# A fused attention and expert block: expert pieces of the whole call instead of two groups, and a smaller causal mask

### What is the reference?

```python
x = rms_norm(hidden_states, ln_in_w)
mixed = jnp.where(vm, x @ v_qkv, x @ l_qkv)
q, k, v = ...
ctx = sdpa(q, k, v, causal=True)
hidden_states = residual + jnp.where(vm, ctx @ v_dense, ctx @ l_dense)
ci = rms_norm(hidden_states, ln_post_cross_w)
cctx = sdpa(heads(ci @ cq_w), ck, cv, causal=False)
hidden_states = hidden_states + cctx @ cdense_w
mi = rms_norm(hidden_states, ln_post_attn_w)
v_out = silu(mi @ v_gate) * (mi @ v_up) @ v_down
l_out = silu(mi @ l_gate) * (mi @ l_up) @ l_down
hidden_states = hidden_states + jnp.where(vm, v_out, l_out)
```

### What does the change do?

All four batches now form one sorted list of 1,024 tokens, so the MLP has nine pieces instead of ten. The pieces come in turns: `NEEDS` says how many batches a piece has to wait for (1, 2, 2, 3, 3, 4, 4, 4, 4), and new code on VectorE (`turns`, some twenty small operations) works out which piece of the sorted list is done in which turn. The MLP's norm is taken by batch in token order, right after the cross-attention; X and the normed rows are stored side by side in DRAM, and one gather of rows of 2 KB fetches both. The read of the tokens' places is put into the planned order of the DMA-issuing engine, and VectorE's `rows` step is gone. The causal mask is built of products with 32 rows (`causal`): for each block of 32 keys, four products on the four row groups of TensorE. The planner gets new estimated times and new weights for its order. Left out below are these weights, most of `turns`, and changes that only follow from the new number of pieces.

```diff
-GROUP = 2
-UNITS = GROUP * S // P + 1
+UNITS = BATCH * S // P + 1
+NEEDS = (1, 2, 2, 3, 3, 4, 4, 4, 4)
...
-    out[:, C_MQ:C_MQ + P] = np.where(i[None, :] > i[:, None], NEG, 0.0)
+    row = i[:, None] % 32
+    for r in range(4):
+        out[:, C_PQ + P * r:C_PQ + P * r + P] = np.where(row == 31, i[None, :] < 32 * r, i[None, :] == 32 * r + row)
+    out[:, C_MQ:C_MQ + 32] = np.where((row == 31) | (i[None, 0:32] > row), NEG, 0.0)
...
-PULL = 0.01
...
+PULL = 0.005
...
+KINDS = {**dict.fromkeys(("p1s", "p2s", "p1c", "p2c"), 32), **dict.fromkeys(("pvs", "pvc"), 1)}
+CHANGE = 0.2
...
+        one("square3", ACTE, 0.9, "cdense.out")
+        one("rstd3", POOL, 1.0, "square3")
+        one("norm3", DVE, 0.9, "rstd3")
+        one("store.norm", SP, 0.7, "norm3")
...
+    def piece(name, engine, us, *after, j, ends=(), **kw):
+        stage[0] = ("mlp", NEEDS[j // 2 if name in ("up", "tanh", "silu", "hT") else j] - 1)
+        add(name, BATCH, j, engine, us, [a if len(a) == 3 else (a[0], BATCH, a[1]) for a in after], ends=[(e[0], BATCH, e[1], e[2]) for e in ends], **kw)
+
+    for u in range(UNITS):
+        piece("gather", POOL, 1.3, ("store.norm", NEEDS[u] - 1, 0), ("rows", -1, 0), *([("miT", u - 5)] if u >= 5 else []), j=u)
+        piece("miT", PE, 0.23, ("gather", u), j=u, take=1)
...
+            change = CHANGE if w["engine"] == PE and KINDS.get(key[0]) != kind else 0.0
+            start = max(at, clock[w["engine"]] + change, got[1], min(slot_free.values()) if w["slot"] else 0.0)
...
+        def tile_of(u): return (near[2], 0) if u == 8 else (home[0], 3) if u == 7 else (home[(u + 1) // 2], 3 * ((u + 1) % 2))
+        def room(u, k):
+            tile, at = tile_of(u)
+            return tile[:, S * (at + k):S * (at + k) + S]
+        def sorted_both(u):
+            return tile_of(u)[0][:, S * tile_of(u)[1]:S * tile_of(u)[1] + 2 * S]
+        def sorted_x(u): return room(u, 0)
+        def sorted_normed(u): return room(u, 1)
+        def sorted_T(u): return room(u, 2).rearrange("p (c k) -> p c k", c=DC)
+        def hidden(u): return near[u % 2][:, 0:FP]
+        def hidden_T(u): return TVL[u % 2][:].rearrange("p e c s -> p (e c s)")[:, 0:NF * P].rearrange("p (i k) -> p i k", i=NF)
...
-            wait(done["ids"], 0)
-            sp.dma_start(rows_of[:], token_at.rearrange("(u p) o -> p (u o)", p=P), allow_slow_non_contiguous=True).then_inc(rows_known.sem, 16)
+            def rows(_, __):
+                wait(done["ids"], 0)
+                sp.dma_start(rows_of[:], token_at.rearrange("(u p) o -> p (u o)", p=P), allow_slow_non_contiguous=True).then_inc(rows_known.sem, 16)
 
             def store(b, _):
                 wait(done["cdense.out"], b)
-                r_ = S * (b % GROUP)
-                sp.dma_start(x_rows[b // GROUP][r_:r_ + S].rearrange("(n p) d -> p n d", p=P), X[:, b]).then_inc(sent[b].sem, 16)
-
-            run(SP, {"store": store})
-            wait(out_stored, BATCH // GROUP - 1)
+                sp.dma_start(x_rows[S * b:S * b + S, 0:D].rearrange("(n p) d -> p n d", p=P), X[:, b]).then_inc(sent[b].sem, 16)
+
+            def store_norm(b, _):
+                wait(done["norm3"], b)
+                sp.dma_start(x_rows[S * b:S * b + S, D:2 * D].rearrange("(n p) d -> p n d", p=P), normed(b, 3)).then_inc(sent[b].sem, 16)
+
+            run(SP, {"rows": rows, "store": store, "store.norm": store_norm})
...
-            def gather(b, u):
-                g = b // GROUP
-                wait(done["rows"], 0)
-                for k in range(GROUP):
-                    wait(sent[GROUP * g + k], 0)
-                pool.indirect_dma_start(sorted_x(g, u), None, x_rows[g], bass.IndirectOffsetOnAxis(ap=rows_in[:, g, u:u + 1], axis=0),
-                                        bounds_check=GROUP * S - 1, oob_is_err=False).then_inc(gathered[u].sem, 16)
-
...
+            def gather(_, u):
+                wait(rows_known, 0, 16)
+                for b in range(NEEDS[u]):
+                    wait(sent[b], 0)
+                if u >= 5:
+                    wait(done["miT"], 0, u - 4)
+                n = S * NEEDS[u]
+                pool.indirect_dma_start(sorted_both(u), None, x_rows[0:n], bass.IndirectOffsetOnAxis(ap=rows_of[:, u:u + 1], axis=0),
+                                        bounds_check=n - 1, oob_is_err=False).then_inc(gathered[u % 5].sem, 16)
...
+            def turns(_, __):
+
+                n = BATCH * NT
+                no, unit = by_rank[:, R_NO:R_ALL], by_rank[:, R_UNIT:R_VFULL]
+                so_far = wide_by(counts[:, 1, 4 + NT - 1:4 + n - 1:NT], [P, BATCH - 1, UNITS])
+                v_full, l_full = (by_rank[:, at:at + (BATCH - 1) * UNITS].rearrange("p (a u) -> p a u", u=UNITS) for at in (R_VFULL, R_LFULL))
+                dve.tensor_tensor(full[:], so_far, v_full, ALU.is_ge)
+                step(dve.tensor_tensor(is_full[:], so_far, l_full, ALU.is_le))
+                step(dve.tensor_tensor(full[:], full[:], is_full[:], ALU.add))
...
+                dve.tensor_copy(whose_int[:], whose[:, 1])
+                dve.tensor_copy(place_int[:], place_of[:]).then_inc(done["turns"].sem, 1)
...
-            def rows(_, __):
-
-                dve.wait_ge(rows_known.sem, 16)
-                for g in range(BATCH // GROUP):
-                    last = dve.tensor_scalar(rows_in[:, g], rows_of[:, UNITS * g:UNITS * g + UNITS], float(GROUP * S * g), None, ALU.subtract)
-                last.then_inc(done["rows"].sem, 1)
...
+            def causal(out):
+
+                for r in range(4):
+                    for j in range(4):
+                        mask = rows(maskq, j).rearrange("p (o k) -> p o k", o=1).to_broadcast([32, out[j].shape[1], 32])
+                        last = mm(out[j][:, :, 32 * r:32 * r + 32], rows(pickq, j)[:, P * r:P * r + P], mask, False, r == 3)
+                return last
...
-                    for j in range(4):
-                        last = mm(out[j].rearrange("p (h k) -> p h k", h=4), identb, spread(maskq, 4), False, True)
+                    last = causal([o.rearrange("p (h k) -> p h k", h=4) for o in out])
                 else:
                     for j in range(4):
                         mm(out[j].rearrange("p (e k) -> p e k", e=2), rows(q, j)[:, u - 1, P:S], rows(k, j)[:, u - 1], True, False)
-                    for j in range(4):
-                        last = mm(out[j].rearrange("p (h k) -> p h k", h=2)[:, :, P:S], identb, spread(maskq, 2), False, True)
+                    last = causal([o.rearrange("p (h k) -> p h k", h=2)[:, :, P:S] for o in out])
                 last.then_inc(done["p1s"].sem, 1)
...
             def miT(b, u):
-                g = b // GROUP
-                wait(done["norm3"], g, u + 1)
-                out = claim(place["miT", b, u][0], done["miT.out"], g, u + 1)
+                wait(gathered[u % 5], u // 5)
+                out = claim(place["miT", b, u][0], done["miT.out"], 0, u + 1)
                 for c in range(DC):
-                    last = nc.tensor.transpose(out[:, P * c:P * c + P], sorted_normed(g, u)[:, P * c:P * c + P], ident)
+                    last = nc.tensor.transpose(out[:, P * c:P * c + P], sorted_normed(u)[:, P * c:P * c + P], ident)
```

More of the change, by code:

```diff
@@ L89 @@
 LAG = {PE: 0.2, ACTE: 0.1, DVE: 0.1, POOL: 0.15, SP: 2.0}
-LANDS = {"gather": 2.5, "ids": 9.0}
-START = {"first": (-67.0, 35.2, -17.3, 24.6), "qkv": (-82.2, 15.0, 5.3, 138.4), "self": (-25.5, -4.5, -41.8, 74.0), "cross": (-78.5, 26.3, 38.8, 89.9), "mlp": (-77.8, 61.7, 187.9, 130.6)}
-WANTED = {"product": 31.4, "bias": 0, "ones": 90.6, "masks": 25.5, "positions": 166.5, "trig": 0, "parts": 48.6, "experts": 134.0, "rank": 21.6, "ids": 111.0, "rows": 31.6}
-PULL = 0.01
+LANDS = {"gather": 2.8, "ids": 8.0, "rows": 4.0, "store.norm": 3.1}
+START = {"first": (-35.8, 12.7, 0.4, -48.6), "qkv": (-24.0, -40.8, 90.2, 271.0), "self": (-90.2, -6.3, 28.9, 12.5), "cross": (-22.6, -33.7, 16.5, 28.1), "mlp": (51.5, 70.9, 23.1, -65.9)}
+WANTED = {"product": 144.2, "bias": 63.1, "ones": 84.7, "masks": 212.9, "positions": 99.0, "trig": 165.1, "parts": 308.2, "experts": 0, "rank": 153.2, "turns": 72.2, "ids": 33.2, "rows": 161.1}
+SOONER = {"p2s": 6.0, "p1c": 6.0, "hT.out0": 9.0, "unheadc": -13.0, "cctxT.out": -15.0, "nmc": 16.0, "k.out": -17.0, "p1s": -22.0, "cctxT": 24.0, "hT": 25.0, "qk": -35.0, "v.out": -35.0, "nT.out": -38.0, "silu": 39.0, "nT": -44.0, "gate.add": 45.0, "pvs": 46.0, "am": -47.0, "cdense": 49.0, "tanh": -65.0, "sels": 67.0, "pT": 69.0, "ckv": 70.0, "splitc": 74.0, "miT": 75.0, "cdense.out": 76.0, "nms.out": 80.0, "qT": -82.0, "up": 89.0, "unheads": 92.0, "down": 95.0, "norm1": 110.0, "dense": -121.0, "cv.out": -155.0, "turn": 292.0}
+PULL = 0.005
 EXPS = ("p2s", "p2c")
+KINDS = {**dict.fromkeys(("p1s", "p2s", "p1c", "p2c"), 32), **dict.fromkeys(("pvs", "pvc"), 1)}
+CHANGE = 0.2
 LOADED = {"in": (5.0, 8.0, 11.0, 15.0), "x": (10.0, 17.0, 21.0, 22.0), "bias": 8.5, "sorting": 8.5, "mask": 14.0, "gate": 9.0, "qkv": 20.0, "late": 25.0, "mlp": 36.0}
```

(107 more changed lines are left out.)

207 lines of the change are left out of this document (95 added, 112 removed).

### What does the profiler show before the change?

The page is one execution under the profiler, slowest core; times in us unless marked ns, Lnnn a source line. Parts: engine busy times, 40 slices in busy tenths (PEclk is TensorE's granted clock), DMA queues, the critical chain, the costliest instruction groups (busy, mean ns, idle before and its releaser), DMA issues.

```text
span 335.4 us, 6252 instructions
## 1 busy us (share of the span) xinstructions
PE 309.4 (92%) x2520; PEld 205.8 (61%) x2520; DVE 181.6 (54%) x323; ACT 125.0 (37%) x257; POOL 82.0 (24%) x118
## 2 busy tenths in 40 slices
PE   7799999997899999999997898899999999899993
PEld 3588585642765775665463655555666688667783
DVE  0677886976537336781795029868422243352341
ACT  1353331210664751318324862351566312232210
POOL 5011537601513520112000053800100014821112
PEclk9999999999999999999999999999999999999998
DMA  7999200000000000000000001100000001100000
GB/s 265 331 414 423 90 2 0 0 0 3 0 4 0 4 0 2 1 2 2 0 33 0 2 3 45 51 0 2 13 2 2 31 6 61 58 24 2 7 26 32
DMA packets 8556, 16.28 MB, mean 49 GB/s; under 512 B 2894, under 2 KB 5584, under 8 KB 8144
## 3 DMA queue, kind: packets, MB, share of 16 engines
q1 hardware_dynamic: 6128, 12.79, 10.2%
q0 software_dynamic: 1216, 2.11, 2.1%
q10 hardware_dynamic: 1184, 0.98, 1.1%
HBM read 14.04 MB, written 2.37 MB: 49 GB/s over the span
## 4 chain that ended last, share of the span: by engine, by line
PE 74%; DVE 7%; DMA 6%; ACT 5%; issue 3%; POOL 1%; SPq 1%; POOLq 0%; DVEq 0%
PE wide L1052 68%; DMA near<-in_near 3%; ACT probs L716 2%; PE wide L1088 2%; DMA token_at<-token_ids,place_int 2%; DVE mx L917 2%; DMA rows_of<-token_at 2%; PE wide L1382 2%; DVE mx L922 1%; PE wide L1253 1%; SPq L508 1%; ACT squares L671 1%; DVE negmax L936 1%; PE wide L1204 1%; DVE X L886 1%
## 5 line engine op out<-in xcount | busy, mean ns | idle before, releaser
L716 ACT ACTIVATE probs<-wide 128x1024 f32<-128x1024 f32 x56 | 54.5, 1026 | 30.5 <-PE wide L1052 30.5
L1052 PE MATMUL wide<-w_up,TVL 128*128 x160 | 50.3, 457 | 2.9 <-DVE mx L922 1.5
L922 DVE TENSOR_REDUCE mx<-wide 128x4 f32<-128x1024 f32 x32 | 37.9, 1220 | 13.8 <-PE wide L1052 13.7
L1052 PE MATMUL wide<-home,near 32*128 32x256 f32 (+2 forms) x528 | 40.1, 375 | 4.7 <-DVE mx L917 1.8
L1052 PE MATMUL wide<-qkv,TVL 128*128 128x512 f32 (+1 forms) x128 | 43.2, 487 | 0.0
L1052 PEld LDWEIGHTS wide<-w_up,TVL 128*128 128x128 f32 x160 | 28.9, 190 | 17.8 <-issue 5.6
L917 DVE TENSOR_REDUCE mx<-wide 128x4 f32<-128x1024 f32 (+1 forms) x24 | 28.2, 1218 | 13.8 <-PE wide L1052 13.8
L1052 PE MATMUL wide<-near,home 32*128 32x512 f32 (+1 forms) x256 | 31.7, 574 | 3.3 <-ACT V L737 1.6
L612 POOL TENSOR_SCALAR_AFFINE_SELECT probs<-probs 128x512 f32<-128x512 f32 (+1 forms) x24 | 18.6, 786 | 61.6 <-ACT probs L716 61.6
L1052 PEld LDWEIGHTS wide<-home,near 32*128 32x128 f32 (+1 forms) x528 | 23.5, 185 | 16.4 <-issue 5.9
L1052 PEld LDWEIGHTS wide<-qkv,TVL 128*128 128x128 f32 x128 | 23.8, 190 | 13.9 <-issue 11.9
(11 more groups left out here) (139 smaller groups left out, 445.1 us busy)
## 6 DMA issues: line engine op xcount, KB each, us to landing
w_up<-in_up SPq DMA_DIRECT2D x2, 1380.0 KB, 17.6
near<-in_near SPq DMA_DIRECT2D x4, 384.0 KB, 6.8
qkv<-in_qkv SPq DMA_DIRECT2D x2, 768.0 KB, 13.1
w_down<-in_down SPq DMA_DIRECT2D x1, 1536.0 KB, 22.0
X<-in_x SPq DMA_DIRECT2D x4, 256.0 KB, 12.1
x_rows<-X SPq DMA_DIRECT2D x4, 256.0 KB, 2.1
norm_w<-in_norm_w SPq DMA_DIRECT2D x1, 512.0 KB, 9.1
probs<-in_mask SPq DMA_DIRECT2D x1, 512.0 KB, 10.8
```

The source lines that it names most:

```text
L716: act.activation(probs[slot][:], wide[place[scores, b, u // 2][u % 2 * 2] // 2][:], ACT.Exp).then_inc(done[name].sem, 1)
L922: dve.tensor_reduce(mx[:, b, n, 2 * hf:2 * hf + 2, 2 * ip:2 * ip + 2], wide[place["p1c", b, u // 2][u % 2 * 2] // 2][:].rearrange("p (j h ...
L1052: return nc.tensor.matmul(out, lhsT, rhs, start=start, stop=stop, skip_group_check=True, **kw)
```

### What were the times without the change?

| | |
|---|---|
| time, median of 3 runs (lowest to highest) | 337.34 us (336.61 to 338.1) |
| the profiled execution: time, span | 337.1 us, 335.4 us |
| granted TensorE clock, mean | 0.997 |
| TensorE matmul busy | 309.4 us, 92% |
| VectorE busy | 181.6 us, 54% |
| ScalarE busy | 125.0 us, 37% |
| GpSimd busy | 82.0 us, 24% |
| of the chain that ended last, TensorE | 74% |
| transposes of the MLP, busy: hidden (x60), normed input (x20) | 8.8 us, 4.0 us |

### Did it help?

New time over old: 0.9381, so faster.

The changed kernel takes 316.22 us (315.53 to 317.19, 4 runs) against 336.98 us for the kernel before on the same chip: a ratio of 0.9381, with a 95% interval of 0.9345 to 0.9417, or 20.8 us less. The profiled execution has a span of 313.8 us at a mean granted clock of 0.994.

| | span | TensorE busy | rest | clock |
|---|---|---|---|---|
| before | 335.4 | 309.4 | 26.0 | 0.997 |
| after | 313.8 | 294.8 | 19.0 | 0.994 |

The account below looks back on a forecast made before the run. TensorE was taken to bound the kernel, busy 309.4 of 335.4 us. Savings of 9.1 + 4 + 2 = 15 us, less 1 us for a less well packed order, gave 323.5 us, range 316 to 331 us.

Parts of the forecast that it names:

- One piece less: MLP on TensorE: the tenth piece's up and down products and transposes go, all on the path; 9.1 us saved.
- The mask: Causal mask on TensorE: 48 turns of four small products save half of its 9.0 us busy time, 4 us.
- The worry that a turn of four small products costs 0.23 us: Causal mask on TensorE: at 0.23 us a turn, 48 turns would cost 11 us and save nothing.
- Piece and mask together: TensorE's work on the tenth MLP piece and causal mask: 13.1 us forecast saved, all on the path.
- The stall: TensorE waits about 2.5 us behind VectorE for the tokens' places; moving the read off VectorE's list saves 2 us.
- TensorE's other idle time: TensorE's gaps apart from the wait for the tokens' places: left as they were, no gain counted.
- a less well packed order: The new planned order of work: 1 us taken back from the 15 us of savings.
- four pieces instead of five follow the last batch: End of the kernel: fewer pieces follow the last batch, and earlier batches' pieces can cover its path; no size given.

### Why was the prediction right in direction, and where it was short?

The forecast was 323.5 us (its terms add up to 323.2) with a range from 316 to 331 us. The time of 316.22 us lies 0.2 us inside the edge of that range, which is luck: 20.8 us were gained where about 14 were forecast.

**The main cause.** The kernel was bound by TensorE, and the change took work off it (its busy time fell from 309.4 to 294.8 us) and closed its gaps (the rest of the span fell from 26.0 to 19.0 us). Between profiles at clocks of 0.994 to 0.997, 21.6 us of span went: 2.8 us by the stall on the tokens' places (moving that one step alone took the span from 335.4 to 332.6 us), 10.8 us more by the smaller mask and the piece less (321.8 us with all three in the kernel before), and 8.0 us by the new order with pieces in turns (313.8 us), of which 6.2 us is TensorE's idle time.

**One piece less, forecast 9.1 us.** In the kernel before with all three parts, the up and down products were busy for 70.6 us instead of 78.1, and the transposes for 1.0 us less: 8.5 us of work. The size was close.

**The mask, forecast 4 us between nothing and 9.0.** It fell from 9.0 to 4.0 us of busy time. The worry that a turn of four small products costs 0.23 us, as turns spread through longer products do, was wrong: sixteen of them, four turns, took 0.30 us back to back.

**Piece and mask together in time.** Forecast were 13.1 us, all of it on the path. TensorE's work fell by 12.9 us but the time by 10.8 us, since 2.1 us turned into waits of the old order.

**The stall, forecast 2 us.** It was worth 2.8 us where the clock held. In two runs the stall was longer: 4.05 us instead of 2.48 with the mask changed alone, and 3.49 us with only the last piece left out, where nothing ahead of the stall differs and the places simply came later. Behind it TensorE went on at a lower clock: eight products took 6.11 and 4.97 us instead of 3.60. Then a stall costs more than its idle time. In the first of these runs the granted clock was 0.50 in the stretch behind the stall, which is 1.2 GHz. The Trainium skill, TensorE: Matmul & The Clock Gate, section What's actually happening, says that the gate passes half or all of the clock by how busy TensorE has been; that 0.50 agrees.

**The step that failed: TensorE's other idle time was left as it was, with 1 us to be lost by a less well packed order.** That term was mis-sized and had the wrong sign: 8.0 us were gained beyond the three parts. The forecast saw that four pieces instead of five follow the last batch and that earlier pieces can cover its path, but gave this no price. Gaps for it stood in the profile of before: 3.2 us at 200 to 220 us, when the first batch had long been stored (at 169.3 us) and no piece could begin until the second was (at 203.4 us), and 1.8 us at 280 to 300 us ahead of the last group. With the pieces of the changed kernel held back as in two groups, and every list the same up to about 195 us, the span was 332.7 us; with the first piece alone held back it was 324.7 us, against 313.8 us (0.981 and 0.966 of the time of the kernel before on the same chip, against 0.938). The last batch was stored at 262 us in all three, so the early pieces were filler that delayed nothing; they came out of the end. Not all that was gained is the turns': a further 2.5 us of idle time at 180 to 200 us had shrunk to 1.0 us, and with the first piece held back it was 1.2 us there.

**What stays open.** Without turns the nine pieces were slower (span 332.7 us) than the two groups with one piece left out, the small mask and the moved step (321.8 us), but the planner's weights had been chosen for the turns. So the two runs show that this order needs its turns, and they do not price the turns alone. How the 8.0 us divide between the turns and the new weights was not run by itself; nor was the norm by batch in token order, which takes square, rstd and norm out of the way between gather and first product.

### What carries over to other kernels?

When an engine is busy for 92% of the span, the other 8% can still be a third of what is to be gained (here 7.0 of 21.6 us): list its gaps with the reason for each, and ask of a change which of them its work could fill. A unit of work that needs fewer inputs can be worth its whole size, if it can start while the others wait: holding back one piece, which is 8.5 us of work, cost 9.2 us. With the sort over the whole call but without turns, and with weights chosen for the turns, only 1.9% of the 6.2% was left. A step that waits for a DMA doesn't belong in the ordered list of a compute engine ahead of work that another engine needs.

### What was not expected of the hardware?

A wait of 2.48 us on TensorE left its clock at full rate; in the runs with waits of 3.49 and 4.05 us at the same place the work behind began at a lower one (0.61 and 0.50 in the stretch from 80 to 84 us), and the eight QKV products took 4.97 and 6.11 us instead of 3.60. The length of one wait does not decide it by itself: with the first piece of the changed kernel held back, a wait of 1.89 us that ended at 202.7 us was followed by a clock of 0.50, and sixteen dense products took 5.38 us instead of 3.62. So the end of a stall, and with it the clock behind, can differ between runs whose work ahead of it is the same, and parts should be compared at the same granted clock. Small products on separate row groups overlap closely: 16 of them, each 188 ns long by the profile, were done in 0.30 us.
